# Window attention in 16-row chunks with tiled products, in a two-stage fp32 kernel on one core

**Profile.** The page is one execution under the profiler, slowest core; times in us unless marked ns, Lnnn a source line. Parts: engine busy times, 40 slices in busy tenths (PEclk is TensorE's granted clock), DMA queues, the critical chain, the costliest instruction groups (busy, mean ns, idle before and its releaser), DMA issues. The chain is left out here.

```text
span 905.9 us, 18105 instructions
## 1 busy us (share of the span) xinstructions
PE 789.8 (87%) x7642; PEld 477.1 (53%) x7642; DVE 542.4 (60%) x679; ACT 485.8 (54%) x666; POOL 286.2 (32%) x190
## 2 busy tenths in 40 slices
PE   2689999797989999989899999899889997586796
PEld 1466754465765445557765444566754432374242
DVE  6574620789965622688978121889946112996702
ACT  3364634865444576866374477867161746432155
POOL 2221320025763220123863110137660100357400
PEclk9999999688868999978799999979899998566698
DMA  2100011000000011000000011000000011000001
GB/s 59 43 9 20 22 28 49 6 14 14 7 1 8 8 41 54 21 7 8 14 8 8 21 41 54 2 1 14 1 1 1 23 51 35 1 1 1 1 1 39
DMA packets 18849, 16.71 MB, mean 18 GB/s; under 512 B 9328, under 2 KB 18672, under 8 KB 18770
## 3 DMA queue, kind: packets, MB, share of 16 engines
q1 hardware_dynamic: 16706, 15.27, 6.2%
q10 hardware_dynamic: 2064, 0.29, 0.2%
HBM read 4.93 MB, written 3.54 MB: 9 GB/s over the span
## 5 line engine op out<-in xcount | busy, mean ns | idle before, releaser
L1231 POOL TENSOR_TENSOR SC<-SC,mx 128x768 f32<-128x768 f32 x48 | 76.5, 1594 | 269.6 <-DVE mx L1048 269.5
L557 PE MATMUL ps<-ZP,wdw 48*64 48x384 f32 x1728 | 146.8, 491 | 2.6 <-DVE ZP L1169 2.6
L1114 DVE SCALAR_TENSOR_TENSOR CT<-TP,vec_sb,CT 112x768 f32<-112x768 f32 x96 | 125.4, 1321 | 1.3
L1100 DVE SCALAR_TENSOR_TENSOR QS<-ZP,vec_sb,QS 112x768 f32<-112x768 f32 x96 | 110.5, 1182 | 0.6
L557 PEld LDWEIGHTS ps<-ZP,wdw 48*64 48x64 f32 x1728 | 66.1, 135 | 80.0 <-issue 74.0
L643 PE MATMUL ps<-vx,PT 128*128 128x52 f32 x576 | 76.5, 295 | 8.4 <-DVE KK L1120 5.1
L643 PEld LDWEIGHTS ps<-vx,PT 128*128 128x128 f32 x576 | 74.9, 211 | 14.9 <-issue 12.6
L1044 DVE TENSOR_TENSOR SC<-ps,bias_sb 128x768 f32<-128x768 f32 x48 | 45.8, 954 | 60.3 <-PE ps L617 59.9
L557 PE MATMUL ps<-G,w_sb 48*64 48x384 f32 x864 | 72.2, 483 | 0.0
L835 ACT ACTIVATE kx<-ps,hmask_sb 112x384 f32<-112x384 f32 x96 | 47.8, 581 | 32.2 <-PE ps L598 32.0
L1086 DVE TENSOR_TENSOR LV<-LV,XB 112x768 f32<-112x768 f32 x24 | 25.6, 1069 | 61.4 <-ACT LV L905 61.3
(11 more groups left out here) (173 smaller groups left out, 1477.6 us busy)
## 6 DMA issues: line engine op xcount, KB each, us to landing
XR<-in_x_dram SPq DMA_DIRECT2D x48, 72.0 KB, 1.9
YB<-YF SPq DMA_DIRECT2D x48, 72.0 KB, 2.2
XA<-XB SPq DMA_DIRECT2D x48, 72.0 KB, 2.2
out_dram<-XB SPq DMA_DIRECT2D x24, 144.0 KB, 2.3
rope_th_sb<-in_rope_th_dram SPq DMA_DIRECT2D x1, 441.0 KB
w_sb<-in_w_dram SPq DMA_DIRECT2D x2, 81.0 KB
wfc_sb<-in_wfc_dram SPq DMA_DIRECT2D x4, 36.0 KB
wsq_sb<-in_vec_dram SPq DMA_DIRECT2D x8, 0.2 KB, 2.0
```

The source lines that it names most:

```text
L557: mm = pe.matmul(slot(job)[half(c, HALF), r * BANK:r * BANK + SPX], w[half(r), tap * HALF:(tap + 1) * HALF], shifted(t, d * CROWS + c * WI ...
L1100: dve.scalar_tensor_tensor(out=rows16(T0[n]), in0=win, scalar=wt, in1=rows16(T0[n]), op0=ALU.mult, op1=ALU.add).then_inc(dwc_step, 1)
L1114: dve.scalar_tensor_tensor(out=ct, in0=win, scalar=wt, in1=ct, op0=ALU.mult, op1=ALU.add).then_inc(lepe_step, 1)
L1231: pool.tensor_tensor(sc, sc, bc_last(mx[:, (u % NSC) * 12:(u % NSC) * 12 + 12], TOK), ALU.subtract).then_inc(sub_ready, 1)
```

**Starting point.**

| | before |
|---|---|
| median of 3 runs | 914.91 us |
| the profiled execution: span | 905.9 us |
| TensorE busy | 789.8 us, 87% |
| VectorE busy | 542.4 us, 60% |
| ScalarE busy | 485.8 us, 54% |
| GpSimd busy | 286.2 us, 32% |
| ScalarE table loads | 1283 ns each; the largest groups 24, 12, 9 and 9 of them |
| chain that ended last: TensorE, VectorE, ScalarE | 17%, 11%, 5% of the span |

**Task.**

```python
# first half (x: 8,48,48,48; windows of 8x8, 4 heads of 12)
xw = x.reshape(B, C, nh, WH, nw, WW).transpose(0, 2, 4, 3, 5, 1).reshape(-1, N, C)
qkv = xw @ qkv_w.T + qkv_b
scores = jnp.einsum('bhnd,bhmd->bhnm', q, k) / jnp.sqrt(d)
attn = jax.nn.softmax(scores + bias, axis=-1)
out = jnp.einsum('bhnm,bhmd->bhnd', attn, v)   # then @ proj_w.T + proj_b
x = x + x1
h = jnp.einsum('bchw,oc->bohw', x, w1_w) + w1_b[:, None, None]
a, b = jnp.split(h, 2, axis=1)
g = a * jax.nn.sigmoid(b)                       # edge-padded by 1
y = conv3x3(g, w2_w) + w2_b                     # leaky 0.2
x = x + leaky(y)
# second half
x = x + dwconv(x, cpe1)
y = ln2d(x); act_res = silu(conv1x1(y)); y = conv1x1(y)
t = silu(dwconv(y)); q, k = elu(t @ qk_w.T + qk_b) + 1; v = t
attn = q_rope @ (k_rope.T @ v) / (q . mean(k)) + dwconv(v)
x = x + conv1x1(attn * act_res)
x = x + dwconv(x, cpe2)
x = x + conv1x1(gelu(conv1x1(ln2d(x))))
```

**Patch.** The first half goes in chunks of 16 rows, three for each pair. q, k, the two gates (w1a, w1b) and the projection (pj) become four-tile products whose output halves stand for the two strips of a chunk instead of the two images. There are four score units for each chunk (image x pair of heads); their weights are 32-row tiles of q, and each product handles the two heads of a 32-row group, so that the masked copies of k are two and not four. In the product with the values, the values are now the weights, in tiles of 32 columns, and the transposed numerators are the moving side; the result is channel-major, so the transpose back (ot) goes away. The sums come from a product with a matrix of ones (sm); ScalarE inverts them by Ln and Exp, and VectorE multiplies once. x is loaded a second time in the layout of the projection's output. The ScalarE table loads are placed by a plan made from the order list instead of before each Ln. The residual sum after the convolution is made in the convolution's layout and moved into ZP by DMA. The lists of all five engines are new; the second half's instructions are otherwise as before.

```diff
-                elif name == "qk":
-                    pe.matmul(ps[0:RG, 0:SPX], wq("q", K1), xs, start=True, stop=True)
-                    pe.matmul(ps[0:RG, BANK:BANK + SPX], wq("k", K1), xs, start=True, stop=True)\
+                elif name in ("q1", "k1"):
+                    turned(job, w4("q" if name == "q1" else "k", slice(0, K1)), XR[(i * CH + n) % 2], C + 1)
...
-                    for wp, head, heads, at in score_blocks(h):
-                        for r in range(2):
-                            for c in range(2):
-                                w = 2 * wp + c
-                                mm = pe.matmul(
-                                    slot(job)[half(c, HALF), r * BANK + at:r * BANK + at + heads * TOK],
-                                    qw[n % 2][half(r), w * TOK:(w + 1) * TOK],
-                                    kx[half(r), (4 * w + head) * TOK:(4 * w + head + heads) * TOK],
-                                    start=True, stop=True)
+                elif name[:2] == "sc":
+                    b, hp = divmod(int(name[2]), 2)
...
+                    for wp in range(NW // 2):
+                        for c in range(2):
+                            for p in range(2):
+                                w, row = 2 * wp + c, p * HALF + hp * QUAD
+                                at = (b * NW + w) * TOK
+                                mm = pe.matmul(
+                                    slot(job)[half(c, HALF), p * BANK + wp * 128:p * BANK + (wp + 1) * 128]
+                                    .rearrange("p (h y x) -> p h y x", h=2, y=WIN),
+                                    qw[row:row + QUAD, at:at + TOK], heads[row:row + QUAD, b, w],
+                                    start=True, stop=True)
...
+                elif name == "sm":
...
+                    for p in range(2):
+                        for u in range(UNITS):
+                            src = PT[unit(i, n, u) % NPT]
+                            mm = pe.matmul(slot(job)[u * QUAD:(u + 1) * QUAD, p * BANK:p * BANK + SPX], ones_sb[:, :],
+                                           src[:, p * SPX:(p + 1) * SPX], start=True, stop=True)
...
+                elif name == "av":
...
+                    for p in range(2):
+                        for w in range(NW):
+                            for u in range(UNITS):
+                                b, hp = divmod(u, 2)
+                                at = (p * NW + w) * VW + (2 * hp + b) * QUAD
+                                to = p * BANK + w * TOK
+                                px = slice(p * SPX + w * TOK, p * SPX + (w + 1) * TOK)
+                                mm = pe.matmul(slot(job)[u * QUAD:(u + 1) * QUAD, to:to + TOK],
+                                               vx[:, at:at + QUAD],
+                                               PT[unit(i, n, u) % NPT][:, px], start=True, stop=True)
...
-                    pe.matmul(dst, wproj_sb[:, :], OT[n % 2].rearrange("p (w y x) -> p w y x", w=NW, y=WIN),
-                              start=True, stop=True).then_inc(fill(job), 1)
-                elif name == "w1":
...
+                elif name in ("w1a", "w1b"):
...
+                    turned(job, w4(name, slice(0, K1)), X1T[:, n * CPX:(n + 1) * CPX], C + 1)
...
+                elif name == "ni":
...
+                    act.activation(pairs(NI), two(job, 128), ACT.Ln).then_inc(free(job), 2)
+                    wait_read(act, job)
+                    act.activation(NI, NI, ACT.Exp, scale=-1.0).then_inc(inv_ready, 1)
...
+                if (name, i, n) in TABLE:
+                    act.preload_act_table_set(TABLE[name, i, n])
...
+                elif name == "nm":
...
+                    dve.tensor_tensor(pairs(NI), two(job, 128), pairs(NI), ALU.mult).then_inc(free(job), 2)
```

More of the change, by code:

```diff
@@ L273, in v, with w4 @@
             return vec_sb[:, VI[n]:VI[n] + 1]
-        head_mask = [hmask_sb[:, h:h + 1] for h in range(HEADS0)]
+        def w4(n, rows):
+            j = TURN.index(n)
+            return wt4_sb[rows, j * HALF:(j + 1) * HALF]
         ones2 = masks_sb[0:TT, 2 + HEADS0:4 + HEADS0]
@@ L327, in build @@
         zeroed = sem("zeroed")
-        x_loaded = [sem(f"x_loaded{s}") for s in range(STRIPS)]
+        x_loaded = [sem(f"x_loaded{d}") for d in range(CH)]
+        xt_loaded = [sem(f"xt_loaded{d}") for d in range(CH)]
         y_placed = [sem(f"y_placed{d}") for d in range(CH)]
@@ L378, in free, with last, before, near @@
             return freed[PLACE[job][0]]
+        def last(*found):
+            return max(found, key=lambda job: PE_AT[job])
+        def before(i, n, by):
+            k = i * CH + n - by
+            return (k // CH, k % CH) if k >= 0 else None
+        def near(i, n):
+            return [(i, d) for d in range(max(n - 1, 0), min(n + 1, CH - 1) + 1)]
+        def unit(i, n, u):
+            return (i * CH + n) * UNITS + u
+        def unit_job(name, q):
+            return (f"{name}{q % UNITS}", q // UNITS // CH, q // UNITS % CH)
         def two(job, rows=RG, n=SPX):
@@ L405, in inner8, with padded_rows, edges_done @@
             return inner(t, d).rearrange("p (b y) x -> p b y x", b=2)
+        def padded_rows(t):
+            return t.rearrange("p (b y x) -> p b y x", b=2, x=PADW)[:, :, :, 1:1 + W]
+        def edges_done(i, n):
+            found = [t for t in jobs(ACT_ORDER) if t[0] == "ed"]
+            found = found[:found.index(("ed", i, n)) + 1]
+            return sum(1 if t[2] == 1 else 2 for t in found)
         def bc_mid(ap, n):
@@ L439, in run @@
             def run(name, i, n):
[L440 to L441 removed]
+                if name == "lx":
+                    old = before(i, n, 2)
+                    wait_filled(sp, last(("q1",) + old, ("k1",) + old, ("v",) + old))
                     load(i, n)
+                elif name == "lt":
+                    if i:
+                        sp.wait_ge(x2_ready, X2_COUNT["x2", i - 1, n])
+                        wait_filled(sp, last(("w1a", i - 1, n), ("w1b", i - 1, n)))
+                    load_turned(i, n)
                 elif name == "py":
                     k = i * CH + n
[L445 to L448 removed]
+                    sp.wait_ge(x2_ready, X2_COUNT["x2", i, n])
+                    if i:
+                        wait_filled(sp, last(*[("d3", i - 1, d) for _, d in near(i, n)]))
+                    for p in range(2):
+                        rows = ZP[:, 1 + n * CROWS + p * WIN:1 + n * CROWS + (p + 1) * WIN, :]
                         for b in range(2):
[L450 to L451 removed]
+                            sp.dma_start(rows[half(b)].rearrange("c y x -> c (y x)"),
+                                         YF[k % 2][half(p), b * XROWS:(b + 1) * XROWS]).then_inc(y_placed[n], 16)
                 elif name == "pa":
@@ L536, in product, with turned @@
                 mm.then_inc(fill(job), 1)
[L538 to L542 removed]
+            def turned(job, w, src, k=C):
                 wait_slot(pe, job)
@@ L569, in run @@
                     wait_slot(pe, job)
-                    pe.matmul(slot(job)[0:RG, 0:1], wproj_sb[:, :], bv_sb[:, :], start=True, stop=True)\
-                        .then_inc(fill(job), 1)
+                    for r in range(2):
+                        mm = pe.matmul(slot(job)[half(r, HALF), r * BANK:r * BANK + 1], wproj_sb[half(r, HALF), :],
+                                       bv_sb[half(r, HALF), :], start=True, stop=True)
+                    mm.then_inc(fill(job), 1)
                 elif name == "s2":
@@ L670, in run @@
                         pe.wait_ge(loaded_b, N_B * 16)
-                    pe.wait_ge(g_padded, i * (STRIPS + 2) + (4, 6, 8)[n])
+                    pe.wait_ge(g_padded, max(edges_done(i, d) for _, d in near(i, n)))
                     conv(job, w2_sb, Gp, n)
@@ L675, in run @@
                         pe.wait_ge(setup_dve, 3)
-                    pe.wait_ge(x2_ready, i * CH + halo_last(n) + 1)
+                    for _, d in near(i, n):
+                        pe.wait_ge(y_placed[d], 64 * (i + 1))
                     conv(job, wdw0, ZP, n)
@@ L804, in _ @@
                 img = slice(b * C, (b + 1) * C)
-                load_a(hmask_sb[half(b), :], masks[img, 2:2 + HEADS0])
+                for g in range(2):
+                    row = b * HALF + g * QUAD
+                    load_a(hmask_sb[row:row + C // 2, :], masks[g * (C // 2):(g + 1) * (C // 2), 2 + 2 * g:4 + 2 * g])
                 load_a(vec_sb[half(b), :], vec[img, :])
@@ L1001, in run @@
                     wait_filled(dve, job)
-                    dve.tensor_tensor(proj_b2, slot(job)[0:RG, 0:1], v("proj_b"), ALU.add).then_inc(free(job), 2)
+                    for r in range(2):
+                        rows = half(r, HALF if r == 0 else C)
+                        dve.tensor_tensor(proj_b2[rows], slot(job)[rows, r * BANK:r * BANK + 1], v("proj_b")[rows],
+                                          ALU.add).then_inc(free(job), 1)
                 elif name == "s2":
@@ L1107, in run @@
```

(2 more changed lines are left out.)

781 lines of the change are left out of this document (416 added, 365 removed).

**Estimate beforehand.** TensorE was taken to bound the kernel between 60 and 725 us. Terms of -65, -14, +18, -23 and +12 gave minus 72 us of its work; two thirds counted, minus 48, gave 866 us, range 832 to 898.

**Outcome.** The kernel now needs 10.2% less time.

The changed kernel takes 818.88 us (median of four runs, 816.76 to 821.09) against 914.57 us (four runs, 906.83 to 917.44) in the same session: ratio 0.898, 95% interval 0.8925 to 0.9036. Some executions of a kernel are over 1.5% slower than its fastest one; medians here include them, ratios and their intervals don't.

What follows compares the result with a forecast made beforehand.

Steps and rivals of the forecast that it cites:

- Coarser units leave dependency gaps, and I count two thirds: Whole kernel: of the 72 us of TensorE work saved, two thirds reach the end, minus 48 us.
- The value products cost 0.046 us each, 53 us together, minus 23.: Softmax-times-values products: 576 instructions for 76.5 us become 1152 at the value projection's 0.046 us each, 53 us: minus 23.
- The scores cost 0.06 us, 70 together, plus 12.: Score products: from 768 to 1152 instructions at 0.06 us each, 70 us against about 58: plus 12.
- Sixty four-tile jobs at 0.75 us, minus 65.: q, k, projection and two gates: about 110 us of whole-array products become 60 four-tile jobs, 45 us: minus 65.
- Neither ScalarE nor VectorE takes over.: Other engines: ScalarE loses most head masking and many 1.28 us table loads, VectorE the reciprocals; neither takes over at once.
- Transposes minus 14: Output transposes on TensorE: they go away, minus 14 us.
- sums plus 18: Softmax sums as TensorE products: 12 jobs of two four-tile rounds at 0.75 us, plus 18 us.

**Why the prediction was wrong.**

Outcome: the kernel went from 914.6 to 818.9 us, 96 us less, where 48 were predicted (866 us). The direction and the bound were right: TensorE sets the pace of the first 720 us (190 of 200 us busy before, 186 after), and the TensorE work taken away came out of the time. The size was wrong by half.

**The main cause of the gain: the new form of the softmax-times-values products.** Before, the numerators were the weights: every product loaded 128 columns of weights and moved 52 columns through them. Now the values are the weights, 32 columns wide, and four products at a time sit on the four column tiles. With 128-column weights and 32 moving columns put back alone the changed kernel took 884.7 us: the new form is worth 66 of the 96. The narrow weights bring most of that: used on one column tile after another they gave 826.4 us, and the four tiles in turn only the last 8. The form of the query, key, gate and projection products (four quarters of the array against the whole array) is worth 18 (837.1 us with it put back), the plan that lets ScalarE keep its activation tables 17 (836.2 us without it). With all three undone the kernel took 920.1 us, against 915.5 for the kernel before beside it (ratio 1.011, 1.002 to 1.020): the three parts carry the whole gain, and the rest of the change costs 5 to 10 us.

An account of TensorE, worked out from the traces, shows where the time goes. "Work" is the time from one product's start to the next one's, waits over 150 ns taken out, with time at half clock halved; "half clock" is what was lost by that; the rest of the span, 19 to 23 us, lies ahead of the first product and behind the last. The record of the clock begins some 23 to 57 us into a span, and half clock before that stands under work.

| us, one profiled execution each | work | half clock | idle | span |
|---|---|---|---|---|
| kernel before | 710 | 79 | 97 | 906 |
| changed kernel | 637 | 64 | 96 | 819 |
| its value products issued twice | 656 | 45 | 91 | 816 |
| its column tiles one after another | 668 | 57 | 78 | 826 |
| its scores issued twice | 671 | 58 | 80 | 832 |
| whole-array products | 673 | 53 | 87 | 836 |
| no plan of the tables | 638 | 69 | 106 | 836 |
| numerators as weights, 32 columns move | 679 | 106 | 72 | 880 |
| the same, 128 columns move | 676 | 62 | 79 | 839 |
| three parts undone | 709 | 113 | 78 | 922 |
| kernel before, 3 value products for 12 | 677 | 84 | 115 | 895 |

Step by step:

- *"Coarser units leave dependency gaps, and I count two thirds"* of the 72 us of TensorE work that the sum took away. This is the step that failed: it took away 24 of the 48 us that were missing, and the gaps didn't come. TensorE stood idle for 97.3 us before and 95.9 after, so 89 us less work gave an 87 us shorter span. Even where the value products cost what the prediction had given them (54 us, column tiles one after another) the kernel took 826.4 us, below the range. The discount isn't wrong as such: in the kernel before, 43 us less of value products with the job lists left as they were gave only 18 us, and idle time rose by 18. The change came with lists of its own. Two runs with rearranged lists were 20 us slower (kernel before) and 23 us slower (changed kernel), so order matters that much. What the new lists brought by themselves stays open, since no kernel had the new products with the old lists.
- *The clock stood in no term.* Of the 89 us, 73 are work counted at full clock and 16 are time at half clock that went away. In the last stage, which the prediction left unchanged, the span fell by 19 us: 82 us of it were at half clock before and 58 after, for nearly the same work (107.4 and 105.5 us at full clock). Why the clock was lower in one kernel than in the other isn't shown.
- *"The value products cost 0.046 us each, 53 us together, minus 23."* This term of the sum was off most, by 31 us. They measured 18 ns each and 20.4 us together, minus 54. The price was borrowed from the value projection, which loads 64 columns of weights per instruction, two tiles at once. With the four column tiles used one after another the same instructions took 47 ns, about the borrowed price; side by side they took 18 (15 at full clock). In the time the 33 us between these two were worth 8. The Trainium skill says under "TensorEngine Tiling (Array Packing)", Key Properties, that different tiles can load weights and multiply in parallel. The trace agrees, with 18 against 47 ns. The Trainium skill, "TensorEngine Tiling (Array Packing)", Instruction Overhead, also gives about 60 cycles for each product, 25 ns at 2.4 GHz as an estimate. The trace doesn't agree: 15 ns were measured at full clock.
- *What the old form cost beyond its own time was not seen.* With 128-column weights an instruction takes 114 ns at full clock whether 32 columns move or 128 (115 ns), so the load sets its price. The Trainium skill, "TensorE: Matmul & The Clock Gate", LDWEIGHTS (loading the stationary operand), gives 107 ns for 128 columns by its formula; the 114 measured lie 7% above. And TensorE ran at half speed for longer: with numerators as weights and 32 columns moving, 236 us of the span; with the same loads and 128 columns moving 150 us, and the kernel 42 us faster (842.8 against 884.7 us). Work at full clock is nearly the same in the two (679 and 676 us) and the loss to half clock is 106 and 62 us, so the clock accounts for the 42 us, and loading for the other 24 of the 66. What in the narrower moving side brings the low clock rests on that one pair, and a second trial didn't bear it out: the kernel before with three wide value products in place of twelve had no higher clock (0.886 to 0.898 against 0.881 to 0.898). In the kernel before itself 79 of 576 value instructions were at half speed, against 195 of 576 with the old form in the changed kernel, so how the 66 us would split there was not measured.
- *"The scores cost 0.06 us, 70 together, plus 12."* They measured 37 ns (34 at full clock), 43.1 us, minus 3. The price leaned on a score job of 1.40 us in the chain of waits of the kernel before. That job lay in a stretch at half clock; four microseconds later the same kind of job took 0.88 at full clock. The price took no account of the clock.
- *"Sixty four-tile jobs at 0.75 us, minus 65."* Here the sum was too kind. They cost 0.90 us (54.2 us), and the five groups that they replace had 94 us from start to start, not the 110 of their summed busy times, which count overlaps with the neighbours. Minus 40 is what was had, and in the time 18.
- *"Neither ScalarE nor VectorE takes over."* True, but the table loads were counted as free. They were worth 17 us (39 loads), and 12 us in the kernel before (18 loads). Without the plan TensorE's idle time is 106 us and not 96, so some of the gaps that the prediction expected are there and the plan closes them.
- *Transposes minus 14, sums plus 18:* -11 and +20.

The sum of TensorE's work, -72, is by luck almost what was measured at full clock, -73. Counted so, the value products gave 25 us more than predicted (-48) and the scores 11 more (+1), the query, key, gate and projection products gave 25 less (-40) and the transposes 5 less, and the products that the sum left out became 5 us dearer. So of the 48 us that the prediction missed, 24 are the discount and 16 the clock. Most of the remaining 8 are the distance between the two profiled executions (87 us) and the two medians (96 us).

One more thing is needed to read such runs. The value of a part isn't its TensorE time. In the changed kernel, value products issued twice (+18 us of them) cost 4 us, column tiles one after another (+33) cost 8, scores twice (+36) cost 15, whole-array products (+41) 18: the account above shows idle time shrinking by up to 17 us and the loss to half clock by up to 18. Only the part that loads wide weights for few moving columns cost all of its time, 66 us for 66. The other way, 5 us less of scores (neighbouring jobs issued in turn) brought no gain that shows: 819.0 us in the median, 807.8 to 821.1. No version tried was shown to beat the changed kernel.

**What to carry to other kernels.**

Where many small products each load a wide weight matrix for few moving columns, swap the operands so that the narrow side is the weight; that brought most of the gain here, and issuing neighbours on different column tiles the rest. Price both forms by busy time over count, from rows at full clock, and look up the granted clock of a row before borrowing its duration. Ask of a TensorE-bound kernel not only how long a group takes but how much of it runs at half clock. In this case a saving with the old job lists arrived at two fifths, and one with lists made for it in full: before discounting, ask which of the two it is. Give the table loads of the stage in which the engines take turns a term of their own.

**What the runs showed of the hardware.**

- Four column tiles of the same 128 rows, 32 columns each, 64 moving fp32 columns: 15 ns from one instruction to the next at full clock with the tiles in turn, 43 ns with one tile used twelve times running. The Trainium skill, "TensorE: Matmul & The Clock Gate", The mechanism, says that a weight load overlaps running products only when the row groups differ; here they don't differ, and the measurement decides.
- With 128x128 weights an instruction takes 114 ns for 32 moving columns and 115 for 128.
- More arithmetic can be faster: 884.7 us became 842.8 when each value product moved 128 columns in place of 32, with the mean granted clock at 0.910 in place of 0.866.
- A value job of the changed kernel at half clock has 29 ns an instruction, 15 at full clock; a job's length by itself doesn't tell which it is.
- More TensorE work can cost almost nothing where it displaces half-clock time: with the value products issued twice, work counted at full clock rose by 19 us, time worked at half clock fell from 127 to 91 us, and the profiled span went from 819.3 to 816.2 us.
- The record of the granted clock begins late, 39 us into the span of the kernel before and 55 us into that of the changed one, and the views show full speed ahead of it; the changed kernel's score instructions took 55 ns there, 34 at full clock later and 56 at half clock.
